# Top-two routing on VectorE: searches for the eight largest, joined one-hots, and a moved list of tiles

**Profile.** One profiled execution on the slowest core, in us unless ns is written; L12 is line 12 of the kernel. 1 busy time (PEld: TensorE's weight loads), 2 busy tenths in 40 slices (PEclk: granted clock), 3 DMA queues, 4 the chain that ended last, 5 costly groups with the idle time before them and its releaser, 6 DMA issues.

```text
span 379.3 us, 6450 instructions
## 1 busy us (share of the span) xinstructions
PE 321.9 (85%) x1955; PEld 189.8 (50%) x1955; DVE 225.1 (59%) x515; ACT 202.9 (54%) x382; POOL 244.5 (64%) x271
## 2 busy tenths in 40 slices
PE   4698757877798885679899899999999999999980
PEld 1455435545665652375574455555555555555530
DVE  3588887879899988878678732333333333333320
ACT  1557568888897796139635234444444444444430
POOL 6486697879999971685461472656667746675441
PEclk9999999999999999999999999999999999999997
DMA  7765446745765508147127554557687657786544
GB/s 247 245 264 196 136 163 199 265 147 165 277 258 188 189 35 242 64 167 232 75 31 275 86 144 80 101 99 116 129 137 115 125 95 123 132 137 107 92 55 55
DMA packets 27551, 56.79 MB, mean 150 GB/s; under 512 B 2624, under 2 KB 13888, under 8 KB 25600
## 3 DMA queue, kind: packets, MB, share of 16 engines
q0 software_dynamic: 8736, 20.45, 29.9%
q1 hardware_dynamic: 17968, 35.39, 27.0%
q10 hardware_dynamic: 816, 0.54, 0.5%
HBM read 37.50 MB, written 18.87 MB: 149 GB/s over the span
## 4 chain that ended last, share of the span: by engine, by line
PE 33%; POOL 22%; issue 17%; DVE 14%; ACT 5%; DMA 4%; POOLq 2%; SPq 0%; DVEq 0%; ACTq 0%
PE bank_h L1328 13%; PE bank_q L1349 6%; POOL x L648 4%; POOL w_in L666 3%; POOL out L687 3%; DVE amax L726 3%; PE bank_t L1313 3%; PE bank_q L1194 2%; POOL w_in L619 2%; POOL gu_lo L584 2%; DVE rmax L756 2%; POOLq L682 2%; PE bank_h L1222 2%; ACT xn L1014 2%; DMA stage<-tokens,gather_at 2%
## 5 line engine op out<-in xcount | busy, mean ns | idle before, releaser
L1328 PE MATMUL bank_h<-gu_hi,xT 128*128 x312 | 103.9, 379 | 0.0
L1328 PE MATMUL bank_h<-gu_lo,xT 128*128 x156 | 59.1, 379 | 0.0
L970 DVE SCALAR_TENSOR_TENSOR xT<-bank_t,xT 128x512 f16<-128x512 f32 x39 | 26.8, 689 | 53.9 <-ACT xT L1104 53.8
L1349 PE MATMUL bank_q<-dn_hi,aT 128*128 x156 | 52.6, 379 | 1.7 <-DVE aT L988 1.4
L1328 PEld LDWEIGHTS bank_h<-gu_hi,xT 128*128 128x128 f16 x312 | 30.5, 98 | 29.3 <-issue 0.2
L666 POOL DMA_INDIRECT w_in<-tokens,gather_at x30 | 29.8, 993 | 17.8 <-issue 7.6
L584 POOL TENSOR_TENSOR gu_lo<-stage,gu_hi 128x1024 bf16<-128x1024 f32 x16 | 34.0, 2135 | 7.5 <-ACT gu_hi L1061 7.3
L978 DVE SCALAR_TENSOR_TENSOR gated<-bank_h,gated 128x256 f32<-128x256 f32 x39 | 16.5, 422 | 32.0 <-ACT gated L1111 32.0
L1111 ACT ACTIVATE gated<-bank_h 128x256 f32<-128x256 f32 x39 | 14.9, 383 | 38.0 <-PE bank_h L1328 38.0
L726 DVE TENSOR_REDUCE amax<-bank_t 128x1 f32<-128x512 f32 x48 | 30.8, 684 | 6.6 <-PE bank_t L1194 4.7
L687 POOL DMA_INDIRECT out<-h,scatter_at x17 | 26.9, 1580 | 11.8 <-DMA out<-h,scatter_at 4.5
(11 more groups left out here) (197 smaller groups left out, 704.5 us busy)
## 6 DMA issues: line engine op xcount, KB each, us to landing
stage<-in_L_ffn_gate_proj SPq DMA_DIRECT2D x8, 512.0 KB, 4.2
stage<-in_L_ffn_up_proj SPq DMA_DIRECT2D x8, 512.0 KB, 4.1
stage<-in_L_ffn_down_proj SPq DMA_DIRECT2D x8, 512.0 KB, 4.9
x<-in_x SPq DMA_DIRECT2D x4, 1024.0 KB, 6.3
out<-x SPq DMA_DIRECT2D x4, 1024.0 KB, 4.6
tokens<-xn SPq DMA_DIRECT2D x4, 1024.0 KB, 4.5
x_in<-in_x SPq DMA_DIRECT2D x3, 1024.0 KB, 7.5
w_in<-in_fside_BxS2xS SPq DMA_DIRECT2D x3, 1024.0 KB, 5.6
```

Source lines behind the costliest of these rows:

```text
L970: dve.scalar_tensor_tensor(out=xT[i % 2][:, 1].rearrange("p c t -> p (c t)"), in0=bank, scalar=X_SCALE, in1=xT[i % 2][:, 0].rearrange("p c ...
L1328: ins = pe.matmul(bank, xT[i % 2][:, part, c], rhs[:, cols], start=(c == 0 and m == 0), stop=(c == C - 1 and m == 2))
L1349: ins = pe.matmul(bank, aT[i % 2][:, part, c], rhs[:, cols], start=(c == 0 and n == 0), stop=(c == FC - 1 and n == 2))
```

**Timings so far.**

| | before |
|---|---|
| median of 3 runs (lowest, highest) | 382.35 us (381.81, 384.08) |
| the profiled execution: time, span | 381.06 us, 379.3 us |
| granted TensorE clock, mean | 0.993 |
| TensorE matmul busy | 321.9 us (85%) |
| VectorE busy | 225.1 us (59%) |
| GpSimd busy | 244.5 us (64%) |
| choose of group 0, on VectorE | 132.68 to 135.73 us |
| choose of group 1, group 2 | 178.47 to 181.10 us, 198.99 to 201.64 us |
| second list of tiles, on VectorE | 213.01 to 215.44 us |

**Computes.**

```python
scores = jnp.einsum('btd,de->bte', x, router_w)
routing_weights, routing_idx = jax.lax.top_k(jax.nn.softmax(scores, axis=-1), K)   # K = 2 of E = 8
routing_weights = routing_weights / jnp.sum(routing_weights, axis=-1, keepdims=True)
onehot = jax.nn.one_hot(routing_idx, E)
dispatched = x[:, :, None, :] * jnp.sum(onehot, axis=2)[..., None]
act = silu(dispatched @ gate_proj) * (dispatched @ up_proj)
expert_out = act @ down_proj
return x + (expert_out weighted by routing_weights, summed over the experts)
```

**Modification.** The two best experts are found with VectorE's search for the eight largest of a row (`max`) and for their positions (`max_index`), one call for each 128 tokens, and the waits stand between stages instead of behind every operation. The one-hots of a step, two operations before, become one of twice the size; `place_of` is laid out for it. `place` is cut into `place` and `pack` (one step each), so that the order of VectorE can name the steps, and in that order the second list of tiles stands between the last two packs. `share` becomes one column that is read 128 times.

```diff
-    "place 2, x low 6, up 5, table 2, list 1, x low 7, indices 1, up 6, a low 4, a low 5, up 7, a low 6, x low 8, "
+    "low 2, up 4, a low 3, x low 5, place 2, pack 6, list 1, pack 7, x low 6, up 5, table 2, x low 7, indices 1, up "
...
-                for k in range(K):
-                    b, p, ch = best[:, k, 0:m], pick[:, k, 0:m], chosen[:, 0:m, k]
-                    then(dve.tensor_reduce(b, score, AX.X, ALU.max))
-                    then(dve.tensor_tensor(w, score, spread(b, shape, 3), ALU.is_equal))
-                    then(dve.tensor_tensor(w, w, liked, ALU.mult))
-                    then(dve.tensor_reduce(p, w, AX.X, ALU.max))
-                    then(dve.tensor_tensor(ch, liked, spread(p, shape, 3), ALU.is_equal))
-                    if k == 0:
-                        then(dve.scalar_tensor_tensor(out=score, in0=ch, scalar=-LEAST, in1=score, op0=ALU.mult, op1=ALU.add))
+                for n in range(m):
+                    for j in range(J):
+                        dve.max(best[:, n, j], score[:, n, j]).then_inc(sem("best_found"), 1)
+                dve.wait_ge(sem("best_found"), J * (GROUPS[g][-1] + 1))
+                for n in range(m):
+                    for j in range(J):
+                        dve.max_index(pick[:, n, j], best[:, n, j], score[:, n, j]).then_inc(sem("picked"), 1)
+                dve.wait_ge(sem("picked"), J * (GROUPS[g][-1] + 1))
+                for n in range(m):
+                    for k in range(K):
+                        dve.tensor_tensor(chosen[:, n, k], spread(expert_number[:], [P, J, E], 1), spread(pick[:, n, :, k], [P, J, E], 2),
+                                          ALU.is_equal).then_inc(sem("chosen"), 1)
+                dve.wait_ge(sem("chosen"), K * (GROUPS[g][-1] + 1))
...
-                        for s in range(2):
-                            then(dve.tensor_tensor(onehot[:, k, s], spread(number[:, :, 0:2], [P, J // 2, P, 2], 1),
-                                                   spread(place_of[:, s, n, k].rearrange("p (h i) -> p h i", i=2), [P, J // 2, P, 2], 2),
-                                                   ALU.is_equal))
+                then(dve.tensor_tensor(onehot[:, k].rearrange("p s h l i -> p (s h) l i"), spread(number[:, :, 0:2], [P, J, P, 2], 1),
+                                       spread(place_of[:, n, k].rearrange("p s (h i) -> p (s h) i", i=2), [P, J, P, 2], 2),
+                                       ALU.is_equal))
...
-                pe.matmul(rank, share[:], spread(base[g][:], [P, m + 1, E], 1), start=True, stop=False)
+                pe.matmul(rank, share[:].to_broadcast([P, P]), spread(base[g][:], [P, m + 1, E], 1), start=True, stop=False)
```

More of the change, by code:

```diff
@@ L10 @@
 I32 = mybir.dt.int32
+U32 = mybir.dt.uint32
 ALU = mybir.AluOpType
@@ L24 @@
 C_SCALE = 1024.0
-LEAST = 1e30
 def in_order(text):
@@ L221, in block_kernel @@
         nothing = sb("nothing", [P, P], BF16)
-        share = sb("share", [P, P], F32)
+        share = sb("share", [P, 1], F32)
         power = sb("power", [P, 2, C], F32)
@@ L236, in block_kernel @@
         hold_v = sb("hold_v", [P, 1], F32)
-        preference = sb("preference", [P, E], F32)
+        expert_number = sb("expert_number", [P, E], F32)
         pad_row = sb("pad_row", [P, TILES], F32)
@@ L250, in block_kernel @@
         expert_col = sb("expert_col", [P, 1], F16)
-        best = sb("best", [P, K, 2, J], F32)
-        pick = sb("pick", [P, K, 2, J], F32)
-        work = sb("work", [P, 2, J, E], F32)
+        best = sb("best", [P, 2, J, E], F32)
+        pick = sb("pick", [P, 2, J, E], U32)
         chosen = sb("chosen", [P, 2, K, J, E], F32)
@@ L262, in block_kernel @@
         slots = sb("slots", [P, 2, K, J * E], F32)
-        place_of = sb("place_of", [P, 2, 2, K, J], F16)
+        place_of = sb("place_of", [P, 2, K, 2, J], F16)
         onehot = sb("onehot", [P, K, 2, J // 2, P, 2], F16)
@@ L555, in select @@
                                    channel_multiplier=step).then_inc(sem("numbers"), 1)
-            iota(preference[:], [[-1, E]], E, 0)
+            iota(expert_number[:], [[1, E]], 0, 0)
             iota(expert_base[:], [[SLOTS * P, E]], 0, 0)
@@ L637, in gap_of @@
                 pool.wait_ge(sem("mask_ready"), g + 1)
-                pool.tensor_tensor(gap[:, 0:m], best[:, 0, 0:m], best[:, 1, 0:m], ALU.subtract).then_inc(sem("gap_made"), 1)
+                pool.tensor_tensor(gap[:, 0:m], best[:, 0:m, :, 0], best[:, 0:m, :, 1], ALU.subtract).then_inc(sem("gap_made"), 1)
                 pool.wait_ge(sem("gap_made"), g + 1)
@@ L818, in choose @@
                 m, chunk = members(g)
-                shape = [P, m, J, E]
                 score = scores[:, chunk].rearrange("p (m j) e -> p m j e", j=J)
-                w = work[:, 0:m]
-                liked = preference[:].unsqueeze(1).unsqueeze(1).to_broadcast(shape)
                 if g == 0:
@@ L864, in place @@
                 then(dve.tensor_scalar(rounding, pos, 1.0 / P, 0.5 / P - 0.5, ALU.mult, ALU.add))
-                then(dve.tensor_scalar(place_of[:, 1, 0:m], rounding, ROUND, ROUND, ALU.add, ALU.subtract))
-                dve.scalar_tensor_tensor(out=place_of[:, 0, 0:m], in0=place_of[:, 1, 0:m], scalar=-float(P), in1=pos,
+                then(dve.tensor_scalar(place_of[:, 0:m, :, 1], rounding, ROUND, ROUND, ALU.add, ALU.subtract))
+                dve.scalar_tensor_tensor(out=place_of[:, 0:m, :, 0], in0=place_of[:, 0:m, :, 1], scalar=-float(P), in1=pos,
@@ new lines, in pack @@
+            def pack(step):
+                b, k = divmod(step, K)
+                g = group_of[b]
+                n = b - GROUPS[g][0]
+                if step >= K:
+                    after_sort(step - K)
+                then(dve.tensor_tensor(onehot[:, k].rearrange("p s h l i -> p (s h) l i"), spread(number[:, :, 0:2], [P, J, P, 2], 1),
+                                       spread(place_of[:, n, k].rearrange("p s (h i) -> p (s h) i", i=2), [P, J, P, 2], 2),
+                                       ALU.is_equal))
+                if n == 0 and k == 0:
+                    batches, m = slice(GROUPS[g][0], GROUPS[g][-1] + 1), len(GROUPS[g])
+                    dve.wait_ge(sem("weighed"), g + 1)
+                    then(dve.tensor_tensor(values[:, 2, batches], weight[:, 0:m], values[:, 1, batches], ALU.subtract))
+                if step > 0:
+                    after_sort(step - 1)
+                for half in range(2):
+                    ins = dve.tensor_tensor(packed[:, :, half], spread(onehot[:, k, 0, half], [P, 3, P, 2], 1),
+                                            spread(values[:, :, b, k, 2 * half:2 * half + 2], [P, 3, P, 2], 2), ALU.mult)
+                    if half == 0:
+                        then(ins)
+                    else:
+                        ins.then_inc(sem("packed"), 1)
@@ L991, in _ @@
             in_turn(dve_order,
-                    {"centre": centre, "choose": choose, "place": place, "table": add_to_table, "list": list_tiles, **({"done": tiles_done} if EARLY else {}),
+                    {"centre": centre, "choose": choose, "place": place, "pack": pack, "table": add_to_table, "list": list_tiles, **({"done": tiles_done} if EARLY else {}),
                      "indices": indices, "x low": x_low, "up": up, "a low": a_low,
```

**Predicted.** TensorE was taken to bound the kernel from about 217 us; 0.50 + 0.86 - 0.4, plus 0.5 before tile 6, plus 0.1 in the first half, made about 1.6 us earlier: 380.7 us, range 378.4 to 382.8.

**Effect.** Run time went down by 0.65%.

| | before | after |
|---|---|---|
| median of 16 runs (lowest, highest) | 383.01 us (381.05, 384.28) | 380.11 us (379.35, 381.28) |
| the profiled execution: time, span | 381.06 us, 379.3 us | 380.05 us, 378.3 us |
| granted TensorE clock of that execution, mean | 0.993 | 0.985 |
| TensorE matmul busy | 321.9 us | 322.3 us |
| VectorE busy | 225.1 us | 222.7 us |

The ratio of after to before is 0.9935, with a 95% interval from 0.9917 to 0.9954: 2.5 us faster (1.8 to 3.2 us). The text goes by this ratio; the two medians differ by 2.9 us. The two traces differ by only 1.0 us. Executions of one kernel spread over 2 to 3 us, and this trace of before was one of its fastest.

The account below looks back on a forecast made before the run.

Parts of the forecast that it names:

- the routing of the last batch: Choice of group 2 and second list, before tile 8: 0.50 + 0.86 - 0.4 us, plus 0.5 us, earlier.
- the first half: Routing of the first group of choices and its one-hots: estimated 0 to 0.2 us, entered in the sum as 0.1 us.
- TensorE bounds the rest: From about 217 us TensorE sets the pace, some 4.6 us per tile of tokens, so nothing later takes the gain back.
- The first choice and the one-hots lie in waits: Group 0 on VectorE: choice at most 1 us shorter, behind it a 0.34 us wait; one-hots in waits, 0.23 us idle.
- The moved list on top of the shorter choice: Around tiles 6 to 8: the moved list's 0.50 + 0.86 - 0.4 us and the shorter choice's 0.5 us add up.
- TensorE's waits behind the list: TensorE no longer stands 0.50 us for the second list, nor 0.86 us before the transposes of tile 8.
- a later last pack: Second list, about 2.3 us, moves into VectorE's 1.70 us idle after step 7's one-hots; last pack about 0.4 us later.
- The gap before tile 6: TensorE's 0.88 us there, read as the expert's register load; group 2's shorter choices, about 0.8 us, uncover 0.5 us.
- The way to the other side: Sixteen searches of about 0.2 us make the first choice 1 us longer, past 0.34 us slack; kernel ends at 383.2 us.

**Why the prediction was right, and what it missed.**

The forecast was 380.7 us from 382.35 us, 1.6 us faster and within 1%; measured were 380.11 us, and a ratio to before that means 2.5 us (1.8 to 3.2 us). Direction and range were right and the size was two thirds. The sum held one term too many and one too few: for the routing of the last batch it had 1.46 us, and 1.16 us came; for the first half it had 0.1 us, and some 0.9 us came. That the two errors partly cancel is luck.

**Main cause.** Two things make up most of the gain. The shorter choice of the two best experts for the last batch (group 2) takes 1.1 us out of the stretch from tile 4 to tile 9 (ScalarE's copies of the two tiles; the last batch's routing lies between them). With this one choice, and `share` read as one column, in the kernel before, the stretch went from 35.52 to 34.41 us and the ratio was 0.9975 (0.9949 to 1.0001). And the longer code of the first choice moves a fetch of VectorE's instructions off the packets of the second gather (the tokens of tile 1), which takes 0.7 us out of TensorE's wait before tile 1: with 17 idle instructions at the start of VectorE's program, and the old routing, the wait went and the kernel was 1.5 us faster (0.5 to 2.4 us). Joined one-hots add 0.2 us: the first table is copied at 155.00 us instead of 155.21. Together 1.1 + 0.7 + 0.2 = 2.0 us, inside the measured interval.

**TensorE bounds the rest: right.** The prediction held that from about 217 us on TensorE sets the pace. From tile 9 to tile 38 every trace takes 134.9 to 135.7 us, whatever was changed, so what is won earlier stays.

**The first choice and the one-hots lie in waits: right.** The product behind the choice starts at 137.62 us before and after; VectorE's wait for the row grows from 0.34 to 0.72 us. Of the one-hots only the first step's 0.20 us is left, for which 0.1 us had stood.

**The moved list on top of the shorter choice: the step that failed.** The sum took 0.50 + 0.86 us of TensorE's waits behind the list as won, 0.4 us as the price of a later last pack, and then added 0.5 us from the shorter choice. The price was right: TensorE's step for the last pack starts at 212.07 us instead of 211.64, 0.43 us later. The addition was wrong. TensorE, which the shorter choice has set 0.95 us ahead, only comes to that pack sooner and now waits 1.39 us for it, so its lead is lost there. Both parts fill the same slack: the list alone shortens the stretch by 0.78 us, the choice of group 2 alone by 1.11 us, the whole change by 1.16 us. With the list put back the kernel is as fast as the change (0.9931 against 0.9935), and the stretch takes 34.37 us against 34.36.

**The gap before tile 6: right mechanism, size doubled.** 0.5 us of the 0.88 us were counted; all of it went (0.95 us at tile 6). The choice is 1.06 us shorter (2.65 to 1.59 us), and TensorE stood behind VectorE's product of tile 3, which comes after that choice: before, it started 0.06 us after that product's end, and after the change the product is ready 1.0 us ahead of it. That the 0.88 us is the load of the expert's number into a register, hidden once TensorE doesn't stand, is not shown: the load stands at that place in the program, but it was not taken out by itself. The like spell behind the list isn't constant either, from 0.50 to 0.86 us in the six traces that have it. The one-column `share` went in with the choice in every kernel without the 0.88 us. Its products took 0.41 us there before and 0.31 us after, so the rows give it 0.1 us at most of their own time.

**What was missing: the code.** The second gather's place in the timing was in no term of the prediction. It lands in 5.7 to 6.0 us in the four traces with the first choices as before and their code in its old place, and in 4.9 to 5.1 us in the five others. In the trace's records of DMA packets, 15 of the gather's 16 completion marks land by 4.56 us after the issue in the kernel before, and the last at 5.23 us; in the second execution of the change the last lands at 4.65 us. The 8 KB fetch runs among those packets at 168.18 us before, and at 159.37 us there. The Trainium skill's page "DMA: Bandwidth & Descriptors", section "Why a DMA increments its semaphore by 16 and not by 1", says that a transfer runs on up to 16 engines that finish independently and counts as done only when all have posted. The trace agrees: one late mark of 16 is the 0.7 us. The page "Runtime: NRT & Kernel Launch" of the Trainium skill, section "Instruction fetch mechanics", says that an engine fetches its code in 16 KiB blocks over a DMA queue of its own and that this is mostly hidden. Here the fetch is 8 KB, and VectorE shows no idle time beside it (it works on from 165.51 to 169.09 us), but the gather does not go unharmed. That fetch and gather share one of the 16 engines is inferred from the one late mark; the trace doesn't name the engine.

**The way to the other side did not come.** The prediction's rival was that searches of 0.2 us each would make the first choice 1 us longer. Eight searches for the maxima took 0.64 us, and a value load with its search for the indices 0.14 us from one to the next; the first choice went from 3.05 to 2.65 us.

**What stays open.** The rows explain about 2.0 us, and the timed median is 2.5 us. The remaining 0.5 us lies within the interval, and single executions differ by more, by where TensorE's clock falls before 190 us; one trace of a kernel can't tell whether the change also moves those falls.

**What to carry to other kernels.**

When two edits shorten the same stretch of a chain, price the second on a timeline in which the first has already moved the engine that waits; slack that one of them fills can't be sold again. When instructions are added or removed, look for instruction fetches among the packets of a transfer that something waits for: a few more instructions, even idle ones, can move the fetch away. And where executions spread wider than the effect, compare the traces between two landmarks around the edit and not by their ends.

**What had not been expected of the hardware.**

- An 8 KB fetch of one engine's instructions delayed another engine's gather by 0.7 us (landing 5.7 to 6.0 us against 4.9 to 5.1 us), in step with the place of the fetch in nine traces: 17 short memsets moved it from 168.2 to 159.6 us.
- With the same program, the granted TensorE clock stayed at 1.00 from 40 to 240 us in one execution of the kernel before and fell to 0.59 and 0.60 in two stretches of 4 us in another, 2.8 us slower. The same dip cost 0.9 us where TensorE and VectorE took turns, and 1.7 us where TensorE worked without a gap.
- Eight searches for the eight largest of 128x8 values that don't wait for each other took 0.64 us, 0.08 us each, where one operation of the old chain on the same 128x64 values cost 0.26 us from start to start.
